# A two-layer graph network on one core: index loads ahead in layer 0, its messages spread and placed in parts, and layer 1's comparison on ScalarE

## The chip, the core and the metric

One core of a Trainium2 chip runs one launch. The metric is the device time of the launch in microseconds; of the kernel before three runs are shown.

## What is computed

100,000 nodes with 16 features, 50,000 edges sorted by their end node `dst`. Two layers; each normalises its input rows (layer norm, then max with 0) and adds its result to the input.

```
# layer 0: edge-conditioned convolution, mean over the edges of a node
h   = silu(edge_attr_8 @ W1 + b1)
We  = (h @ W2 + b2).reshape(-1, 16, 16)
msg = einsum('ei,eio->eo', x[src], We)
out = segment_sum(msg, dst) / max(count, 1) + x @ root + bias
out = layernorm(out) ; result silu(out + x)
# layer 1: attention over the edges of a node, for each of the 16x16 entries
w_m, w_a = (efeat @ W_msg + b_msg), (efeat @ W_attn + b_attn)
e1, e2   = w_m * feat[src], w_a * feat[src]
attn     = exp(e2 - segment_max(e2)) / segment_sum(exp(...))
ft       = segment_sum(e1 * attn).sum(axis=1)
```

## The kernel before

The edges are padded to 392 tiles of 128. A chunk is 8 tiles, 1024 edges; there are 49 chunks. Five instruction streams are written out by hand: SyncE (SP) for most DMA issues, GpSimd (POOL) for indirect DMAs, TensorE (PE), ScalarE (ACT) and VectorE (DVE). They wait for one another by semaphores, and each stream works strictly in its written order.

**Layer 0** works on pairs of chunks, four chunks to one turn of the loop; the first four and the last five chunks stand outside it. For chunk c (index i, pair q, chunk of the pair b):
- SP (`chunk`, L516) begins an even chunk with `load_pair` (L464: the source indices and the node rows of the pair two ahead, after a wait for `l0_hx`) and `load_split`. Then it issues, for the chunk before, eight stores of `acc` (`put`, L490, in parts of 3, 3 and 2 tiles; each reads its row number from memory, L496, before the DMA of L497), the edge load two chunks ahead (`load_edges`, L476, one buffer `ea8`), and `keep_msg` (L500).
- POOL (`gather`, L710) waits for the loads of the pair, index and node rows on one semaphore, and issues 16 indirect gathers of source rows (L720).
- PE (`chunk`, L834): `weights` 0 and 1 (L806, edge matrices, banks 0 and 1), `place_msg` parts 0 and 1 of chunk c - 1 (L816, one-hot times messages, banks 6 and 7), two transposes (L847), `weights` 2 and 3, `hidden` of chunk c + 1 (L826, banks 2 and 3), `place_msg` part 2 of chunk c - 1, and the product with the root matrix (L863, L864).
- ACT (`chunk`, L1064): copies the transposes (L1073), then for chunk c + 1 the Silu of `hidden` (L1029), then `one_hot` of chunk c: eight Squares (L1037) and one Relu over all (L1040), which releases `l0_hot`; then it copies the root product and does squares and casts.
- DVE (`even` and `odd` of `chunk`, L1541): four times `products` (L1464) and `sums` (L1475), between them `accumulate` of the eight tiles of chunk c - 1 (L1512), the layer norm of the next pair (`row_sums` L1530, `rows_less_mean` L1536, small steps, `rows_scaled` L1457), `places` (L1484), and at the end `spread` (L1495): messages times places into `mx`, 128x1024.

A placement of part p waits for `l0_mx` (spread), `l0_hot` and, for its bank, for accumulations: part 0 until the sixth tile of the chunk before is accumulated, part 2 until the third tile of its own chunk is.

Between the layers the nodes are worked on in blocks of 12 x 1024.

**Layer 1** works in slots of two tiles, four slots to a chunk, eight slots to a turn; 196 slots. In slot k each stream handles several stages of a pipeline for slots k, k-1, ... k-6:
- DVE: `En` (L1851, twice, edge weights times rows), `wv` (L1859, two inputs in SBUF), the running maxima (L1876, twice), in one of four slots the difference `dd` (L1892; elsewhere PE adds it by an identity product, L987, and ACT copies it, L1233), `at` (L1898, exponentials times reciprocals, two inputs in SBUF), the sums (L1904), the layer norm steps of the next chunk, and once per chunk `same_segment` (L1838): `Sm`, 128x1024, 1 where two edges have the same `dst`.
- ACT: `MT` (L1200), Ln and Exp of the denominator (L1206, L1208, into `lnd` and `Rd`), `asum` (L1214), `Lm` (L1220, `Sm` scaled by a column), `ex` (L1231, or L1228 after DVE's `dd`), `dd` (L1233).
- PE: edge weights (L942), transposes (L954, L965), denominator (L973), maxima back to the edges (L984), weighted sums (L995, banks 6 and 7 in turn).
- POOL: per chunk eight gathers of rows (L751) and eight scatters of results (L761).
- SP: four stores of rows per slot and, once per chunk, the loads of the next (L627 to L630).

## Time and profile before

| | |
|---|---|
| median of 3 runs | 2053.98 us (2051.32 to 2059.55) |
| the profiled execution, own time | 2041.2 us |
| its span | 2039.4 us, 38834 instructions |
| busy share PE, DVE, ACT, POOL | 78%, 84%, 57%, 60% |
| mean granted TensorE clock | 0.915 |

Shares of busy time are means over stages with different limits; layer 0 runs to some 705 us, the node blocks to some 890 us, layer 1 to some 1940 us. A row of busy time by stretches gives the stretch and its length, the busy time of PE, PE's weight loads, DVE, ACT and POOL with their instructions (x), the granted TensorE clock, the busy share of the DMA engines, and GB/s. A row of waits gives who waited for whom, the total in us, how many times, and the longest. In a row of a group of instructions the figures behind the bar are the busy time, the mean of one in ns, and the idle time of the engine just before them with what ended it. In a timeline the first figure is the start, the second the length; matmuls are pipelined, so a length holds the drain too.

### The profile page before, as it was taken

To read this page: it belongs to the slowest core of one execution; us is meant where nothing else is said; L and a number is where in the kernel's file an instruction comes from. 1 tells how busy PE (TensorE), PEld (TensorE's weight loads), DVE (VectorE), ACT (ScalarE), POOL (GpSimd) and SP (SyncE) were. 2 spreads that over 40 slices of the span, in tenths; PEclk is the share of its full clock that TensorE was granted. 3 is DMA by queue.
4 is the path that set the end of the run, shared out by engine and by line. 5 is a ranking of instruction groups with operands and counts; after the bars stand their busy time and mean duration, and the time that the engine had idled before them with its cause. 6 is when DMAs were issued, how large, how long until landed. Compare 5 with 4: busy or idle time off the path is not lost.

```text
span 2039.4 us, 38834 instructions
## 1 busy us (share of the span) xinstructions
PE 1587.1 (78%) x7660; PEld 1189.3 (58%) x7660; DVE 1717.4 (84%) x3437; ACT 1156.6 (57%) x2603; POOL 1214.2 (60%) x1196
## 2 busy tenths in 40 slices
PE   4577777777778579649999989899898988989811
PEld 2355455555555465237777777777777777777611
DVE  8897878878888679559999999999999999999752
ACT  1355445554445654127777777777777777777620
POOL 6665565555664000046777777777777777777531
PEclk8898988998888789769999999999999999999955
DMA  6633333333333433422222222222222222222165
GB/s 199 194 72 79 78 77 77 79 74 77 73 77 78 122 98 96 133 72 82 57 79 58 61 77 57 82 58 70 70 58 82 58 73 67 58 82 59 32 162 156
DMA packets 287579, 173.05 MB, mean 85 GB/s; under 512 B 103620, under 2 KB 269410, under 8 KB 287388
## 3 DMA queue, kind: packets, MB, share of 16 engines
q1 hardware_dynamic: 233892, 150.79, 25.2%
q0 software_dynamic: 38240, 9.70, 4.3%
q10 hardware_dynamic: 15354, 11.66, 1.7%
q14 instruction: 76, 0.62, 0.1%
q8 instruction: 17, 0.28, 0.1%
HBM read 104.79 MB, written 68.07 MB: 85 GB/s over the span
## 4 chain that ended last, share of the span: by engine, by line
issue 20%; POOL 17%; DVE 16%; SPq 15%; DMA 15%; PE 12%; ACT 3%; DVEq 1%; POOLq 0%; ACTq 0%
POOL arena L720 6%; POOL ft_tab L761 6%; DMA arena<-in_dst_dram 6%; POOL arena L751 4%; SPq L496 4%; SPq L497 3%; DMA out_dram<-arena 2%; DVE arena L1876 2%; SPq L657 2%; DMA ft_tab<-arena 1%; DVE arena L1851 1%; SPq L627 1%; DMA arena<-in_x_dram,arena 1%; DVE arena L1898 1%; PE psum L973 1%
## 5 line engine op out<-in xcount | busy, mean ns | idle before, releaser
L751 POOL DMA_INDIRECT arena<-x_tab,arena x392 | 377.7, 964 | 315.2 <-DMA arena<-in_src_cols_dram 196.6
L720 POOL DMA_INDIRECT arena<-in_x_dram,arena x392 | 396.9, 1013 | 253.8 <-DMA arena<-in_x_dram 126.7
L761 POOL DMA_INDIRECT ft_tab<-arena x392 | 421.9, 1076 | 134.9 <-issue 113.7
L1851 DVE TENSOR_TENSOR arena<-psum,arena 128x512 f32<-128x512 f32 x392 | 267.8, 684 | 24.1 <-PE psum L942 19.4
L984 PE MATMUL psum<-arena 128*128 128x256 f32 x784 | 236.9, 394 | 43.5 <-ACT arena L1200 43.4
L806 PE MATMUL psum<-w_sb,arena 128*128 128x256 f32 x784 | 223.1, 428 | 42.8 <-DVE arena L1464 39.2
L1876 DVE TENSOR_TENSOR_SCAN arena<-arena,psum 128x256 f32<-128x256 f32 x392 | 245.9, 669 | 0.0
L995 PE MATMUL psum<-arena 128*128 128x256 f32 x784 | 202.4, 381 | 5.3 <-DVE arena L1859 5.3
L942 PE MATMUL psum<-wstack,arena 99*128 99x512 bf16 x392 | 151.7, 388 | 67.2 <-DMA arena<-in_dst_dram 58.8
L806 PEld LDWEIGHTS psum<-w_sb,arena 128*128 128x128 f32 x784 | 157.4, 214 | 78.8 <-DVE arena L1464 50.1
L973 PE MATMUL psum<-arena 128*128 128x256 f32 x784 | 201.8, 380 | 0.0
L816 PE MATMUL psum<-arena 128*128 128x136 f32 x784 | 140.4, 332 | 77.4 <-DVE arena L1495 46.5
L816 PEld LDWEIGHTS psum<-arena 128*128 128x128 f32 x784 | 119.0, 225 | 139.2 <-issue 94.1
L984 PEld LDWEIGHTS psum<-arena 128*128 128x128 f32 x784 | 140.4, 190 | 99.6 <-ACT arena L1200 84.7
L1029 ACT ACTIVATE arena<-psum,b_sb 64x512 f32<-64x512 f32 x98 | 61.5, 676 | 206.0 <-PE psum L826 206.0
L987 PE MATMUL psum<-arena,ident_sb 128*128 128x256 f32 x588 | 174.9, 379 | 0.0
L1231 ACT ACTIVATE arena<-psum 128x512 f32<-128x512 f32 x147 | 87.5, 595 | 140.6 <-DVE arena L1898 132.2
L995 PEld LDWEIGHTS psum<-arena 128*128 128x128 f32 x784 | 149.1, 191 | 26.8 <-DVE arena L1859 6.5
L1904 DVE TENSOR_REDUCE arena<-arena 128x32 f32<-128x512 f32 x196 | 133.3, 680 | 34.2 <-DMA ft_tab<-arena 33.3
L1206 ACT ACTIVATE arena<-psum 128x512 f32<-128x512 f32 x196 | 117.2, 598 | 77.6 <-PE psum L973 77.1
L1512 DVE SCALAR_TENSOR_TENSOR arena<-arena,psum 128x136 f32<-128x136 f32 x391 | 136.4, 349 | 25.4 <-PE psum L816 21.4
L1464 DVE TENSOR_TENSOR arena<-psum,arena 128x512 f32<-128x512 f32 x196 | 134.2, 685 | 17.6 <-PE psum L806 17.2
(215 smaller groups left out, 3333.6 us busy)
## 6 DMA issues: line engine op xcount, KB each, us to landing
agg_tab<-arena SPq DMA_DIRECT2D x392, 68.0 KB
arena<-flag_tab SPq DMA_DIRECT2D x49, 512.0 KB
arena<-in_dst_dram SPq DMA_DIRECT2D x49, 512.0 KB
row_tab<-arena SPq DMA_DIRECT2D x784, 4.0 KB
agg_tab<-arena SPq DMA_DIRECT2D x4, 1666.0 KB, 12.8
arena<-agg_tab SPq DMA_DIRECT2D x8, 816.0 KB, 4.8
arena<-in_x_dram SPq DMA_DIRECT2D x50, 128.0 KB, 2.1
arena<-in_x_dram,arena POOLq DMA_INDIRECT x392
```

Of the source, the lines that this page charges most:

```text
L720: pool.indirect_dma_start(out=xin[q][:, b, t, :], out_offset=None, in_=x, in_offset=bass.IndirectOffsetOnAxis(ap=src0[q][:, b * CT + t:b * ...
L751: pool.indirect_dma_start(out=rows1[b][:, t, :], out_offset=None, in_=x1_tab, in_offset=bass.IndirectOffsetOnAxis(ap=src1[b][:, t:t + 1], ...
L761: pool.indirect_dma_start(out=ft_tab, out_offset=bass.IndirectOffsetOnAxis(ap=sc1[b][:, t:t + 1], axis=0), in_=fts[b][:, t, :], in_offset= ...
L806: ins = pe.matmul(bank[s % 2][0:P, k * W:(k + 1) * W], hid[b][:, t * P:(t + 1) * P], w2_sb[:, :], start=True, stop=True)
L816: ins = pe.matmul(bank[6 + (b + part) % 2][:, (t - 3 * part) * LM:(t - 3 * part + 1) * LM], hot[b][:, t, :], mx[b][:, t, :, :].rearrange(" ...
L942: pe.matmul(bank[t][0:P, :], stk[b][:, (2 * s + t) * P:(2 * s + t + 1) * P], wstack[:, :], start=True, stop=True).then_inc(l1_A, 1)
L973: ins = pe.matmul(bank[5][0:P, t * W:(t + 1) * W], Sm[b][:, 2 * s + t, :], ex[q][:, t, :], start=True, stop=True)
L984: ins = pe.matmul(bank[4][0:P, t * W:(t + 1) * W], Lm[b][:, 2 * s + t, :], MT[q][:, t, :], start=True, stop=alone)
L987: ins = pe.matmul(bank[4][0:P, t * W:(t + 1) * W], ident_sb[0:P, 0:P], En[(k - 2) % 8][:, t, 1, :], start=False, stop=True)
L995: ins = pe.matmul(bank[6 + q][0:P, t * W:(t + 1) * W], Sm[b][:, 2 * s + t, :], wv[q][:, t, :], start=True, stop=True)
L1851: V.tensor_tensor(En[k % 8][:, t, :, :].rearrange("p m (o i) -> p m o i", i=C), bank[t][0:P, :].rearrange("p (m o i) -> p m o i", m=2, i=C ...
L1876: ins = V.tensor_tensor_scan(Mx[q][:, h, :], flg[b][:, 2 * s * P:(2 * s + 2) * P], bank[2][:, h * 2 * P:(h + 1) * 2 * P], 0.0, ALU.min, AL ...
```

## The change

Layer 0: the source indices get a load of their own, `load_src`, three pairs ahead, and a semaphore `l0_src`; POOL's gather waits for that and for `l0_hx`; `ea8` gets two buffers; the edge load moves ahead of the puts; `spread` is done in halves and the messages are announced twice; PE places parts 1 and 2 of chunk c - 1 earlier and part 0 of chunk c in chunk c. Layer 1: ACT computes `apart` = (dst - dst')^2 and from it `Sm` and `Lm` by Relu; `same_segment` leaves DVE; `dst` is read as float from a new table; `Rd` and `at` lie in PSUM (banks 5 and 7), the weighted sums use bank 6 alone; DVE computes `dd` in two of four slots.

```
-DVE_SUB = (2,)
+DVE_SUB = (0, 2)
...
-        ea8 = carve(128, CE)
+        ea8 = [carve(128, CE) for _ in range(2)]
...
# SP
-                sp.dma_start(src0[q][:, 0:n * CT], src_cols[:, bass.ds(2 * g * CT, n * CT)]
-                             ).then_inc(first_src if isinstance(i, int) and g == 0 else l0_x[q], 16)
...
+            def load_src(i, q):
+
+                g = 2 * i + q
+                if later(i, g - 1):
+                    sp.wait_ge(l0_c, g - 1)
+                sp.dma_start(src0[q], src_cols[:, bass.ds(2 * g * CT, 2 * CT)]).then_inc(l0_src[q], 16)
...
-                if later(i, c):
-                    sp.wait_ge(l0_z, c)
-                sp.dma_start(ea8[0:K8, :], ea8T[:, bass.ds(c * CE, CE)]).then_inc(l0_in, 16)
+                if later(i, c - 1):
+                    sp.wait_ge(l0_z, c - 1)
+                sp.dma_start(ea8[b][0:K8, :], ea8T[:, bass.ds(c * CE, CE)]).then_inc(l0_in[b], 16)
...
+                if b == 1:
+                    p = after(i, q, 0, 6)
+                    if full or 2 * p[0] + p[1] < PAIRS:
+                        load_src(p[0], p[1])
...
-                if not first:
-                    for part in range(2):
-                        put(*before(i, q, b), part)
                 a = after(i, q, b, 2)
                 if full or 4 * a[0] + 2 * a[1] + a[2] < NCH:
                     load_edges(*a)
                 if not first:
-                    put(*before(i, q, b), 2)
+                    for part in range(3):
+                        put(*before(i, q, b), part)
                 keep_msg(i, q, b)
...
+                wait_pos(sp, l1_apart, 4 * (c - 1))
+                sp.sem_inc(l1_sp, 1)
...
# POOL
+                pool.wait_ge(l0_src[q], 16 * (i + 1))
                 pool.sem_inc(l0_gate, 1)
+                if later(i, 2 * i + q - 1):
+                    pool.wait_ge(l0_hx, 2 * i + q - 1)
+                    pool.sem_inc(l0_gate, 1)
...
# PE, place_msg
-                pe.wait_ge(l0_mx, c + 1)
+                pe.wait_ge(l0_mx, 2 * c + (1 if part == 0 else 2))
                 pe.wait_ge(l0_hot, c + 1)
                 wait_pos(pe, l0_acc, 8 * c + (-2, 0, 3)[part])
...
# PE, chunk
                 weights(i, q, b, 0)
                 weights(i, q, b, 1)
                 if not first:
-                    place_msg(c - 1, 1 - b, 0)
                     place_msg(c - 1, 1 - b, 1)
+                weights(i, q, b, 2)
+                if not first:
+                    place_msg(c - 1, 1 - b, 2)
...
                 ins.then_inc(l0_ht, 1)
-                weights(i, q, b, 2)
                 weights(i, q, b, 3)
                 if not last:
                     hidden(c + 1, 1 - b)
-                if not first:
-                    place_msg(c - 1, 1 - b, 2)
+                place_msg(c, b, 0)
                 pe.wait_ge(l0_htc, c + 1)
...
# PE, layer 1
-                    wait_pos(pe, l1_ln, n)
+                    wait_pos(pe, l1_at, n)
+                    pe.wait_ge(l1_S, n + 1)
...
-                    wait_pos(pe, l1_ac, n - 1)
+                    wait_pos(pe, l1_ac, n)
                     for t in range(2):
-                        ins = pe.matmul(bank[6 + q][0:P, t * W:(t + 1) * W], Sm[b][:, 2 * s + t, :], wv[q][:, t, :],
+                        ins = pe.matmul(bank[6][0:P, t * W:(t + 1) * W], Sm[b][:, 2 * s + t, :], wv[q][:, t, :],
...
# ACT, layer 1
-                    nc.scalar.activation(Rd[q], lnd[q], ACT.Exp, scale=-1.0).then_inc(l1_R, 1)
+                    nc.scalar.activation(both(bank[5][0:P, :]), lnd[q], ACT.Exp, scale=-1.0).then_inc(l1_R, 1)
...
-                    act.wait_ge(l1_S, 2 * i + (k - 1) // 4 + 1)
+                    act.wait_ge(l1_apart, n + 1)
+                    wait_pos(act, l1_F, n - 7)
+                    nc.scalar.activation(Sm[b][:, 2 * s:2 * s + 2, :], apart[q], ACT.Relu, bias=1.0, scale=-1.0).then_inc(l1_S, 1)
                     wait_pos(act, l1_B, n - 7)
-                    for t in range(2 * s, 2 * s + 2):
-                        ins = nc.scalar.activation(Lm[b][:, t, :], Sm[b][:, t, :], ACT.Copy,
-                                                   scale=dc1[b][:, 1, t:t + 1])
+                    for t in range(2):
+                        ins = nc.scalar.activation(Lm[b][:, 2 * s + t, :], apart[q][:, t, :], ACT.Relu,
+                                                   bias=dc1[b][:, 1, 2 * s + t:2 * s + t + 1],
+                                                   scale=dc1[b][:, 2, 2 * s + t:2 * s + t + 1])
...
+                    for t in range(2):
+                        ins = nc.scalar.activation(apart[q][:, t, :], dsb[b][:, (2 * s + t) * P:(2 * s + t + 1) * P], ACT.Square,
+                                                   bias=dc1[b][:, 0, 2 * s + t:2 * s + t + 1], scale=-1.0)
+                    ins.then_inc(l1_apart, 1)
...
# DVE, layer 0: spread(i, q, b, k, after) works on half k, waits for l0_msg 2 * c + k + 1; half 0 stands
# ahead of sums 3, half 1 where spread stood; places stands behind products 0; sums 1 and 3 release l0_msg
...
# DVE, layer 1
-                        V.tensor_tensor(wv[q5], at, En[(k - 5) % 8][:, :, 0, :], ALU.mult).then_inc(l1_w, 1)
+                        V.tensor_tensor(wv[q5], both(bank[7][0:P, :]), En[(k - 5) % 8][:, :, 0, :], ALU.mult).then_inc(l1_w, 1)
...
-                    V.tensor_tensor(at, ex[q], Rd[q], ALU.mult).then_inc(l1_at, 1)
+                    V.tensor_tensor(both(bank[7][0:P, :]), ex[q], both(bank[5][0:P, :]), ALU.mult).then_inc(l1_at, 1)
...
+                V.tensor_scalar(dc1[b][:, 2, :], dc1[b][:, 1, :], -1.0, None, ALU.mult).then_inc(l1_dc, 1)
...
-                if valid(i, k) and k % 4 == 0:
-                    same_segment(i, k // 4)
```

## Rows read from the trace of the kernel before

**Rows 1.** Busy time by stage: layer 0's loop and tail, layer 1.

```profile
100.00:640.00 540.00, 420.48 (x1801) 286.37 (x1800) 441.05 (x1009) 262.32 (x646) 321.81 (x320) 0.90 0.33 77
1000.00:1850.00 850.00, 766.48 (x4020) 614.34 (x4020) 799.52 (x1607) 616.57 (x1366) 654.46 (x642) 1.00 0.23 68
```

**Rows 2.** Everything that SP waited for, 120 to 640 us.

```profile
SPq L496 <- DVE arena L1512: 0.7, 1, 0.7
```

**Rows 3.** Timeline of DVE, first products of chunks 4 and 48.

```profile
99.78 0.69 DVE L1464 TENSOR_TENSOR arena<-psum,arena 128x512 f32<-128x512 f32 x1 [1.21 <-PE psum L806]
...
681.59 0.68 DVE L1464 TENSOR_TENSOR arena<-psum,arena 128x512 f32<-128x512 f32 x1
```

**Rows 4.** Groups of instructions, 120 to 640 us, DVE's row sums.

```profile
L1530 DVE TENSOR_REDUCE arena<-arena 128x48 f32<-128x768 f32 x19 | 18.1, 953 | 54.1 <-DMA arena<-in_x_dram,arena 54.1
```

**Rows 5.** Groups of instructions on POOL, 1000 to 1850 us.

```profile
L761 POOL DMA_INDIRECT ft_tab<-arena x321 | 347.7, 1083 | 97.8 <-issue 93.6 <-DMA arena<-in_src_cols_dram 4.3
L751 POOL DMA_INDIRECT arena<-x_tab,arena x321 | 307.7, 959 | 97.8 <-issue 97.2 <-DVE arena L1904 0.6
```

**Rows 6.** Groups of instructions on DVE, 1000 to 1850 us.

```profile
L1904 DVE TENSOR_REDUCE arena<-arena 128x32 f32<-128x512 f32 x160 | 108.8, 680 | 27.4 <-DMA ft_tab<-arena 27.4
L1838 DVE TENSOR_TENSOR arena<-arena 128x1024 f32<-128x1024 int32 x40 | 48.6, 1216 | 0.0
L1892 DVE TENSOR_TENSOR arena<-arena,psum 128x512 f32<-128x512 f32 x41 | 27.9, 680 | 0.0
...
L1813 DVE TENSOR_SCALAR arena<-arena 128x8 f32<-128x8 f32 x41 | 9.7, 237 | 0.0
```

**Rows 7.** Timeline of PE and ACT around one chunk end in layer 0.

```profile
405.02 2.21 PE L816 MATMUL psum<-arena 128*128 128x136 f32 x12 [1.94 <-DVE arena L1495]
...
407.45 2.84 PE L806 MATMUL psum<-w_sb,arena 128*128 128x256 f32 x8
...
410.22 1.93 PE L826 MATMUL psum<-arena,w_sb 128*64 128x512 f32 x4
...
412.27 1.25 ACT L1029 ACTIVATE arena<-psum,b_sb 64x512 f32<-64x512 f32 x2 [4.15 <-PE psum L826]
...
412.65 0.38 PE L863 MATMUL psum<-root_sb,arena 128*128 128x128 f32 x2
...
413.70 1.99 PE L806 MATMUL psum<-w_sb,arena 128*128 128x256 f32 x8
...
415.89 1.06 ACT L1040 ACTIVATE arena<-arena 128x1024 f32<-128x1024 f32 x1
...
417.20 1.65 PE L816 MATMUL psum<-arena 128*128 128x136 f32 x12 [1.51 <-DVE arena L1512]
...
418.91 1.89 PE L806 MATMUL psum<-w_sb,arena 128*128 128x256 f32 x8
```

**Rows 8.** Timeline of DVE: first product and third accumulation, an odd and an even chunk.

```profile
405.07 0.68 DVE L1464 TENSOR_TENSOR arena<-psum,arena 128x512 f32<-128x512 f32 x1
...
410.12 0.35 DVE L1512 SCALAR_TENSOR_TENSOR arena<-arena,psum 128x136 f32<-128x136 f32 x1
...
416.94 0.68 DVE L1464 TENSOR_TENSOR arena<-psum,arena 128x512 f32<-128x512 f32 x1
...
420.68 0.35 DVE L1512 SCALAR_TENSOR_TENSOR arena<-arena,psum 128x136 f32<-128x136 f32 x1
```

**Rows 9.** Busy time in a stretch of 10 us, layer 0.

```profile
405.00:415.00 10.00, 9.98 (x42) 7.33 (x43) 9.50 (x28) 3.53 (x10) 7.56 (x9) 0.83 0.38 86
```

**Rows 10.** Timeline of DVE and POOL at 1464 us, layer 1.

```profile
1464.08 0.69 DVE L1859 TENSOR_TENSOR arena<-arena 128x512 f32<-128x512 f32 x1
1464.12 1.49 POOL L761 DMA_INDIRECT ft_tab<-arena  x1 [0.30 <-issue]
...
1465.91 0.97 POOL L761 DMA_INDIRECT ft_tab<-arena  x1 [0.30 <-issue]
```

**Rows 11.** Groups of instructions, 120 to 640 us, PE's placements.

```profile
L816 PE MATMUL psum<-arena 128*128 128x136 f32 x624 | 112.9, 334 | 61.7 <-DVE arena L1495 35.8 <-ACT arena L1040 18.4 <-DVE arena L1512 7.6
```

More of the change, by code:

```diff
@@ L223, in gnn_kernel @@
         flg = [carve(128, CE) for _ in range(2)]
-        dsb = [carve(P, CE, I32) for _ in range(2)]
-        dc1 = [carve(P, 2 * CT).rearrange("p (k t) -> p k t", k=2) for _ in range(2)]
+        dsb = [carve(P, CE) for _ in range(2)]
+        dc1 = [carve(P, 3 * CT).rearrange("p (k t) -> p k t", k=3) for _ in range(2)]
         sc1 = [carve(P, CT, I32) for _ in range(2)]
@@ L235, in gnn_kernel @@
         lnd = [carve(P, 2 * W).rearrange("p (t w) -> p t w", t=2) for _ in range(2)]
-        Rd = [carve(P, 2 * W).rearrange("p (t w) -> p t w", t=2) for _ in range(2)]
-        at = carve(P, 2 * W).rearrange("p (t w) -> p t w", t=2)
         wv = [carve(P, 2 * W).rearrange("p (t w) -> p t w", t=2) for _ in range(2)]
         asum = [carve(P, 2 * W) for _ in range(2)]
+        apart = [carve(P, 2 * P).rearrange("p (t e) -> p t e", t=2) for _ in range(2)]
+        place[0] = max(place[0], base1 + 20 * ENDS + 2 * EG * C + 3 * NN * C)
         fts = [carve(P, CT * C).rearrange("p (t c) -> p t c", t=CT) for _ in range(2)]
@@ L371, in gnn_kernel @@
         l1_S = sem("l1_S")
+        l1_apart = sem("l1_apart")
+        l1_dc = sem("l1_dc")
         l1_L = sem("l1_L")
@@ L550, in _ @@
             load_edges(0, 0, 1)
+            load_src(0, 1)
             load_pair(0, 1)
@@ L629, in load1 @@
                 sp.dma_start(flg[b], bcast_rows(flag_tab[bass.ds(c * CE, CE)], 128, CE)).then_inc(l1_in[b], 16)
-                sp.dma_start(dsb[b], bcast_rows(dst[bass.ds(c * CE, CE)], P, CE)).then_inc(l1_in[b], 16)
+                sp.dma_start(dsb[b], bcast_rows(dst_tab[bass.ds(c * CE, CE)], P, CE)).then_inc(l1_in[b], 16)
             def load_idx(i, k):
@@ L821, in hidden @@
             def hidden(c, b):
-                pe.wait_ge(l0_in, 16 * (c + 1))
+                pe.wait_ge(l0_in[b], 8 * (c - b) + 16)
                 wait_pos(pe, l0_h, c)
                 for k in range(2):
-                    ins = pe.matmul(bank[2 + k][0:HID, 0:CE // 2], w1_sb[:, :], ea8[:, k * CE // 2:(k + 1) * CE // 2],
+                    ins = pe.matmul(bank[2 + k][0:HID, 0:CE // 2], w1_sb[:, :], ea8[b][:, k * CE // 2:(k + 1) * CE // 2],
                                     start=True, stop=True)
@@ L877, in _ @@
                 chunk(c // 4, c // 2 % 2, c % 2, last=(c == NCH - 1))
-            for part in range(3):
+            for part in range(1, 3):
                 place_msg(NCH - 1, (NCH - 1) % 2, part)
@@ L1102, in _ @@
             act.dma_start(flag_tab.rearrange("(p n) -> p n", p=FP), dq).then_inc(s_flagst, 16)
+            act.wait_ge(s_flag, 2)
+            act.dma_start(dst_tab.rearrange("(p n) -> p n", p=FP), dn.bitcast(F32)).then_inc(s_flagst, 16)
             for dst_ap, src_ap in (
@@ L1297, in wide @@
                 return a.rearrange("p (n a) -> p n a", a=1).broadcast_to([P, rows, C])
-            V.memset(ea8, 0.0)
+            V.memset(ea8[0], 0.0)
+            V.memset(ea8[1], 0.0)
             V.memset(w1_sb[:, :], 0.0)
@@ L1488, in places, with spread @@
                                             ALU.is_equal))
-            def spread(i, q, b, after):
-                c = 4 * i + 2 * q + b
+            def spread(i, q, b, k, after):
+                c, n = 4 * i + 2 * q + b, slice(k * CT // 2, (k + 1) * CT // 2)
                 dve.wait_ge(s_dve, after)
-                dve.wait_ge(l0_msg, c + 1)
-                V.tensor_tensor(mx[b][:, :, :, 0:C], mx[b][:, :, :, C:C + 1].broadcast_to([P, CT, NL, C]),
-                                msg[b].rearrange("p t (l c) -> p t l c", l=1).broadcast_to([P, CT, NL, C]), ALU.mult
-                                ).then_inc(l0_mx, 1)
+                dve.wait_ge(l0_msg, 2 * c + k + 1)
+                V.tensor_tensor(mx[b][:, n, :, 0:C], mx[b][:, n, :, C:C + 1].broadcast_to([P, CT // 2, NL, C]),
+                                msg[b][:, n, :].rearrange("p t (l c) -> p t l c", l=1)
+                                .broadcast_to([P, CT // 2, NL, C]), ALU.mult).then_inc(l0_mx, 1)
             def accumulate(i, q, b, t):
@@ L1552, in even @@
                     products(i, q, b, 0)
+                    here = places(i, q, b)
                     sums(i, q, b, 0)
@@ L1567, in even @@
                     running(4)
-                    here = places(i, q, b)
+                    spread(i, q, b, 0, here)
                     sums(i, q, b, 3)
@@ L1573, in even @@
                     running(6)
-                    spread(i, q, b, here)
+                    spread(i, q, b, 1, here)
                     running(7)
@@ L1578, in odd @@
                     products(i, q, b, 0)
+                    here = places(i, q, b)
                     if ln:
@@ L1603, in odd @@
                     running(4)
-                    here = places(i, q, b)
+                    spread(i, q, b, 0, here)
                     if ln:
@@ L1614, in odd @@
                         rows_scaled(*nxt, m)
-                    spread(i, q, b, here)
+                    spread(i, q, b, 1, here)
                     running(7)
@@ L1997 @@
     sent = {
-        "x": padded(a["x"], N, 0), "src_cols": padded(a["src"], E, 0).reshape(T, P).T, "dst": dst,
+        "x": padded(a["x"], N, 0), "src_cols": padded(a["src"], E + CE, 0).reshape(T + CT, P).T, "dst": dst,
         "dst_cols": dst_tiles.T, "dst_after": after.T,
```

44 lines of the change are left out of this document (23 added, 21 removed).

## The prediction

> **What bounds the kernel now.** I read the stages first, since one share of busy time over both layers hides two different limits [rows 1]. In layer 0 no engine is full: over 540 us VectorE (DVE) is busy 82% and TensorE (PE) 78%. In layer 1 DVE is busy 94%, PE 90%, ScalarE (ACT) 73%, GpSimd (POOL) 77%.
>
> In layer 0 the next view is the waits of the queues. SP waited 0.7 us in 520 us [rows 2]: its instruction stream, above all the eight puts of a chunk with a row number read ahead of each, is full. It takes 13.2 us per chunk: the first product of chunk 4 starts at 99.78 and that of chunk 48 at 681.59 [rows 3], so 581.8 us for 44 chunks, 26.45 us for a pair. DVE's wait for the gathered rows, 54.1 us in 19 pairs [rows 4], 2.8 us per pair, is a result of SP's lateness: POOL's gather waits for loads that SP issues after the puts. Whatever shortens the gather alone leaves SP's stream as long as before.
>
> In layer 1 the group rows of POOL are decisive. 321 scatters of 1083 ns and 321 gathers of 959 ns, each with some 0.305 us of "issue" behind it and almost no wait for anybody [rows 5]: 8 x 1.388 + 8 x 1.264 = 21.2 us per chunk, which is the 850 us over 40 chunks. POOL is the bound, although its busy share is 77%. DVE waits 27.4 us for POOL's scatters before L1904 [rows 6].
>
> **Layer 0, loads.** The index load, one per pair, moves a chunk and more ahead and gets a wait of its own; no SP instruction goes away, one or two register operations per pair come. Its wait, for the row centring one pair back, has long passed there, so nothing is held behind it; the edge load moves ahead of the puts, and with two buffers its wait is looser. The gather now starts when `rows_scaled` frees the buffer, so DVE's 2.8 us wait goes, but SP stays: alone this is worth nothing in the loop (nothing to +3 us). In the last five chunks, where SP is not full, it may be worth 3 us. I take -3. The second `ea8` buffer costs one memset at the start, under waits for the first loads, and the float copy of `dst` 0.4 us: nothing.
>
> **Layer 0, spread in two parts.** The same 1024 elements in two instructions: about 0.14 us more of DVE per chunk, beside other work.
>
> **Layer 0, the first three tiles in the same chunk.** This is the step that I expect to decide. `place_msg(c, b, 0)` now stands on PE after `hidden(c + 1)` and before the root product of chunk c and `weights(c + 1, 0)`. It waits for `l0_hot` of chunk c. ACT makes that hot matrix only after the Silu of `hidden(c + 1)`. In the rows [rows 7]: `hidden` starts at 410.22, Silu at 412.27, the Relu that ends the hot matrix runs 415.89 to 416.95. So 6.73 us pass from the start of `hidden` to the hot matrix. Before, PE did the root product (412.65) and the next weights (413.70) inside this time, and DVE found them ready. Now both are queued behind the waiting placement, and DVE's first product of chunk c + 1 behind them. And `hidden` itself now stands behind part 2 of the previous chunk's placement, which waits for DVE's third accumulation. That closes a ring around every chunk. [...]
> - hot ready to first placement 0.25 (416.95 to 417.20); three tiles 0.75 (six and the transposes take 417.20 to 418.91, 1.71, of which I give a tile 0.25 and the transposes 0.2); root product 1.05 (412.65 to 413.70); the first weights to DVE's product 1.1 (half of the 1.99 us for two sets, and a semaphore) [rows 7];
> - DVE from its first product to the end of the third accumulation: even chunk 416.94 to 421.03, odd chunk 405.07 to 410.47 [rows 8], with a gap of some 0.2 us taken out in each and 0.14 us for `places` put in: 4.0 and 5.3;
> - then to the start of `hidden` 1.9: semaphore 0.2, two tiles 0.5, transposes 0.2, one set of weights 1.0 (half of 1.89) [rows 7];
> - `hidden`, Silu, hot matrix 6.73.
>
> Outside DVE this is 11.8 us; even 15.8, odd 17.1, a pair 32.9 us against 26.45.
>
> PE stands idle for about 5 us in each turn of this ring. [...] I take 1.5: 35.9 us per pair. Then SP, at 26.45, is no bound, and the ring is.
>
> Sum for layer 0: 22 pairs x (35.9 - 26.45) = +208; the chunks before the fourth, partly under DVE's setup work, +5; the tail -3. **+210 us**, with bounds +144 (no clock loss: 142 + 5 - 3) and +276 (twice the loss).
>
> **Layer 1, what leaves DVE.** `same_segment`, 1.22 us per chunk, goes; one addition like L1892 comes, 0.68 us, and one multiplication of 128x8, 0.2 us [rows 6]. DVE's 19.99 us of work per chunk (799.5 us in 40) becomes about 19.65. Alone this is worth nothing while POOL needs 21.2.
>
> **Layer 1, what it does to POOL.** The scatter that starts 0.04 us behind DVE's L1859, which has two SBUF inputs, takes 1.49 us; the one behind it 0.97 [rows 10]. The mean of 1083 ns is above 970 by 0.11 us, 0.9 us per chunk of eight. The change gives `wv` and `at` an input in PSUM and takes `same_segment` away, which were the large DVE instructions with both inputs in SBUF. I take it that most of the lengthening goes: 0.75 us per chunk of 0.9, for the 44 chunks in which POOL is full, -33 us; bounds 0 and -40. [...]
>
> **Layer 1, what covers the rest.** DVE writes `at` into PSUM, which no row shows: between 0, as the PSUM reader L1892 is no slower than others, and 0.1 us each, 0.4 per chunk, 18 us in all; I take 0, under POOL's time. ACT gets eight Squares of 128x128 (2.4 us, from the end of Silu at 413.52 to 415.89) and four Relus of 128x256 (1.1 to 1.5 us) [rows 7], and loses one copy: +3.3 us per chunk against 5.8 us idle (233 of 850 us) [rows 1]. If that cover were gone, ACT would set the pace with nothing gained. PE loses four products by the identity per chunk; its third sum now waits for ACT's copy out of the one bank 6, under PE's 2.1 us idle per chunk. The denominator product waits for `at` of the slot before, which DVE has ended while PE still does transposes. SP's loads of the next chunk get a wait for ACT's Squares of the chunk before the last, which is older than the waits that stand there.
>
> **Sum.** +210 - 33 = +177 us. Against the profiled execution's 2041.2 that is 2218; its time lies 13 us under the median of the runs, 2054, and I forecast for the median: **2231 us**.
>
> **Rivals.**
> 1. The clock does not fall further. Ring 32.9 per pair: 2054 + 142 + 5 - 3 - 33 = 2165. For it: in layer 1 the clock is 1.00 at a busy share of 90%; against it [rows 9]. Chance 0.15.
> 2. The ring as forecast, and layer 1 gains nothing, as ACT or the PSUM writes take POOL's place: 2264 to 2282; or twice the clock loss, 2297. Together 0.15.
> 3. Other side: the placement finds its hot matrix ready, so PE is not held, SP stays the bound of layer 0 and only layer 1 moves: 2054 - 33 - 3 = 2018. Its place is `place_msg(c, b, 0)`; it decides if the ring is under SP's 26.45 us, so if 3.2 us per chunk of my terms were not in series. Against it: 61.7 us of PE's waits before L816 already have DVE L1495 and ACT L1040 behind them [rows 11], in the old order with more time. Chance 0.10.
> 4. The ring is real but much of it overlaps, layer 0 loses 30 to 80 us: 2050 to 2100. Chance 0.05.
> My forecast 0.55.
>
> **Numbers.** The range 2135 to 2300 holds the forecast with its clock bounds, rival 1 and rival 2; outside are rivals 3 and 4. A measurement of this kernel tells about 0.5%, 10 us, from no change. Faster 0.10 (rival 3), within 0.03 (part of rival 4), slower 0.87.
>
> **What would show it.** Right: DVE's first products 18 us apart in layer 0, an idle of DVE before L1464 of 4 us per chunk released by PE, PE's placement waiting for ACT L1040, SP waiting for DVE, no wait before the row sums L1530, clock under 0.85; in layer 1 scatters near 0.98 us and 20.4 us per chunk. Wrong: SP still without waits in layer 0, or scatters of 1.49 us with the PSUM operands.

## The result, and the profile after

The changed kernel takes 2311.4 us (median of 4 runs, 2307.9 to 2312.9) against 2054.1 us: ratio 1.126, 95% interval 1.122 to 1.129. I had forecast 2231 us with a range up to 2300, so the direction was right, and the size lies outside the range. The profiled execution has a span of 2310.4 us at a granted clock of 0.863.

Layer 0 first. Busy time by stretches (columns as in [rows 1]): layer 0's loop, layer 1, and 6 us around one end of a chunk, of the kernel after:

```profile
100.00:640.00 540.00, 354.58 (x1256) 250.17 (x1256) 319.15 (x761) 189.71 (x460) 225.79 (x227) 0.77 0.24 55
1250.00:2100.00 850.00, 747.68 (x3861) 578.17 (x3860) 791.53 (x1650) 759.83 (x1813) 621.91 (x644) 1.00 0.25 68
581.00:587.00 6.00, 6.00 (x19) 4.78 (x20) 0.81 (x3) 1.72 (x4) 1.89 (x2) 0.50 0.32 57
```

In the loop of layer 0 DVE works 59% of the time instead of 82%, and the granted clock is 0.77 instead of 0.90. In the last row it is 0.50, half of full speed.

SP's waits, 120 to 640 us, of the kernel after, and the first products of chunks 4 and 48:

```profile
SPq L504 <- DVE arena L1547: 154.3, 52, 6.7
```

```profile
116.35 0.69 DVE L1499 TENSOR_TENSOR arena<-psum,arena 128x512 f32<-128x512 f32 x1 [1.11 <-PE psum L821]
...
945.25 0.69 DVE L1499 TENSOR_TENSOR arena<-psum,arena 128x512 f32<-128x512 f32 x1 [6.46 <-PE psum L821]
```

SP waited 0.7 us before [rows 2] and is no longer the bound. A pair of chunks takes 828.9 / 22 = 37.7 us against 26.45 [rows 3]. Where the time stands is in the timeline of PE, ACT and DVE at one end of a chunk, kernel after (to be laid beside [rows 7]):

```profile
573.89 1.93 PE L841 MATMUL psum<-arena,w_sb 128*64 128x512 f32 x4
...
575.94 1.26 ACT L1045 ACTIVATE arena<-psum,b_sb 64x512 f32<-64x512 f32 x2 [2.43 <-PE psum L841]
...
577.09 2.44 ACT L1053 ACTIVATE arena<-count_sb,arena 128x128 f32<-128x128 f32 x8
...
579.56 1.06 ACT L1056 ACTIVATE arena<-arena 128x1024 f32<-128x1024 f32 x1
...
580.85 1.72 PE L831 MATMUL psum<-arena 128*128 128x136 f32 x6 [5.03 <-ACT arena L1056]
...
582.37 0.63 PE L878 MATMUL psum<-root_sb,arena 128*128 128x128 f32 x2
...
584.08 3.78 PE L821 MATMUL psum<-w_sb,arena 128*128 128x256 f32 x8
...
586.19 0.69 DVE L1499 TENSOR_TENSOR arena<-psum,arena 128x512 f32<-128x512 f32 x1 [7.72 <-PE psum L821]
```

`hidden` (L841), Silu, Squares and Relu pass in series, 573.89 to 580.62, with PE idle for 5.03 us; then the placement, the root product and the weights (x8 in 3.78 us against 1.99 us in [rows 7]), and DVE's product 7.72 us late.

Layer 1, POOL's and PE's groups of instructions, 1250 to 2100 us, kernel after:

```profile
L776 POOL DMA_INDIRECT ft_tab<-arena x320 | 313.6, 980 | 97.5 <-issue 96.0 <-DMA arena<-in_src_cols_dram 1.5
L766 POOL DMA_INDIRECT arena<-x_tab,arena x324 | 308.5, 952 | 133.0 <-issue 105.6 <-DMA arena<-in_src_cols_dram 25.8 <-DVE arena L1935 1.5
...
L1011 PE MATMUL psum<-arena 128*128 128x256 f32 x644 | 177.9, 399 | 98.9 <-ACT arena L1231 98.9
```

The scatters fell from 1083 to 980 ns [rows 5] and POOL now waits 25.8 us for indices, so it isn't full any more. But PE waits 98.9 us in 161 slots for ACT's copy out of bank 6. One slot of the timeline, kernel after:

```profile
1503.69 1.03 PE L989 MATMUL psum<-arena 128*128 128x256 f32 x4
...
1504.84 0.60 ACT L1223 ACTIVATE arena<-psum 128x512 f32<-128x512 f32 x1 [0.25 <-PE psum L989]
1505.47 0.60 ACT L1225 ACTIVATE psum<-arena 128x512 f32<-128x512 f32 x1
...
1506.00 0.58 ACT L1231 ACTIVATE arena<-psum 128x512 f32<-128x512 f32 x1
...
1506.73 1.10 PE L1011 MATMUL psum<-arena 128*128 128x256 f32 x4 [0.95 <-ACT arena L1231]
...
1508.98 1.03 PE L989 MATMUL psum<-arena 128*128 128x256 f32 x4
```

Denominator (L989), Ln, Exp, the copy of the third sum (L1231), the next third sum (L1011, 0.95 us late), and PE's stages behind it up to the next denominator: 5.3 us from one denominator to the next. The chunks of layer 1 take 21.04 us (1009.7 us from the first to the last) against 21.08 (1011.7).

By the two profiled executions the 271 us between them divide so; the middle column is the prediction's:

| | forecast | measured |
|---|---|---|
| 22 pairs of layer 0, 26.45 us each before | +208 | 22 x (37.68 - 26.45) = +247 |
| chunks 0 to 3 | +5 | 116.3 - 99.8 = +17 |
| from chunk 48 to the first `En` | -3 | 212.9 - 208.0 = +5 |
| chunks of layer 1 | -33 | 1009.7 - 1011.7 = -2 |
| from the last chunk to the end | 0 | 142.6 - 138.1 = +4.5 |
| sum | +177 | +271 |

The medians differ by 257 us, not 271: by their own times the profiled execution of before lay 13 us under its median, and that of after 1 us over.

### The profile page after: what moved, and what is told of

Its sections match the earlier page's. It is cut to its first block, busy times and chain, and to the rows that moved or that the text cites. A ratio compares the mean times of both kernels' runs of the same rounds, so it can differ in the third digit from the quotient of the medians.

```text
span 2310.4 us, 39428 instructions
## 1 busy us (share of the span) xinstructions
PE 1666.4 (72%) x7464; PEld 1230.3 (53%) x7464; DVE 1711.3 (74%) x3537; ACT 1334.3 (58%) x3142; POOL 1165.0 (50%) x1196
## 4 chain that ended last, share of the span: by engine, by line
PE 49%; ACT 20%; issue 12%; DVE 10%; DMA 5%; SPq 1%; ACTq 1%; POOL 1%; DVEq 1%; POOLq 0%
PE psum L1011 8%; PE psum L821 7%; PE psum L989 7%; PE psum L831 5%; ACT arena L1053 5%; ACT arena L1223 5%; ACT arena L1231 5%; PE psum L841 4%; PE psum L957 3%; PE psum L969 3%; PE psum L980 3%; PE psum L878 2%; ACT arena L1056 2%; DMA out_dram<-arena 2%; DMA arena<-dst_tab 2%
## 5 line engine op out<-in xcount | busy, mean ns | idle before, releaser
L735 POOL DMA_INDIRECT arena<-in_x_dram,arena x392 | 390.2, 995 | 481.7 <-DVE arena L1492 341.3
L776 POOL DMA_INDIRECT ft_tab<-arena x392 | 383.8, 979 | 142.0 <-issue 116.7
L831 PE MATMUL psum<-arena 128*128 128x136 f32 x784 | 177.5, 379 | 315.0 <-ACT arena L1056 239.9
L831 PEld LDWEIGHTS psum<-arena 128*128 128x128 f32 x784 | 154.1, 269 | 383.0 <-issue 303.4
L1011 PE MATMUL psum<-arena 128*128 128x256 f32 x784 | 216.4, 398 | 121.3 <-ACT arena L1231 121.2
L821 PE MATMUL psum<-w_sb,arena 128*128 128x256 f32 x784 | 283.8, 513 | 20.4 <-DVE arena L1499 17.0
L1011 PEld LDWEIGHTS psum<-arena 128*128 128x128 f32 x784 | 132.8, 189 | 204.7 <-issue 162.8
L821 PEld LDWEIGHTS psum<-w_sb,arena 128*128 128x128 f32 x784 | 194.2, 266 | 60.9 <-DVE arena L1499 18.2
L989 PE MATMUL psum<-arena 128*128 128x256 f32 x784 | 201.8, 380 | 0.1
L1089 ACT ACTIVATE arena<-psum 128x256 f32<-128x256 f32 x49 | 18.8, 383 | 282.3 <-PE psum L864 190.5
L1223 ACT ACTIVATE arena<-psum 128x512 f32<-128x512 f32 x196 | 117.0, 597 | 100.4 <-PE psum L989 98.6
L1239 ACT ACTIVATE arena<-arena 128x128 f32<-128x128 f32 x392 | 169.8, 482 | 0.0
L1000 PEld LDWEIGHTS psum<-arena 128*128 128x128 f32 x784 | 143.3, 190 | 38.3 <-ACT arena L1218 18.7
L1929 DVE TENSOR_TENSOR psum<-arena,psum 128x512 f32<-128x512 f32 x196 | 135.3, 690 | 5.9 <-ACT psum L1225 5.7
L989 PEld LDWEIGHTS psum<-arena 128*128 128x128 f32 x784 | 133.8, 190 | 10.5 <-issue 0.3
```

What stands on the lines that cost most here:

```text
L735: pool.indirect_dma_start(out=xin[q][:, b, t, :], out_offset=None, in_=x, in_offset=bass.IndirectOffsetOnAxis(ap=src0[q][:, b * CT + t:b * ...
L776: pool.indirect_dma_start(out=ft_tab, out_offset=bass.IndirectOffsetOnAxis(ap=sc1[b][:, t:t + 1], axis=0), in_=fts[b][:, t, :], in_offset= ...
L821: ins = pe.matmul(bank[s % 2][0:P, k * W:(k + 1) * W], hid[b][:, t * P:(t + 1) * P], w2_sb[:, :], start=True, stop=True)
L831: ins = pe.matmul(bank[6 + (b + part) % 2][:, (t - 3 * part) * LM:(t - 3 * part + 1) * LM], hot[b][:, t, :], mx[b][:, t, :, :].rearrange(" ...
L989: ins = pe.matmul(bank[5][0:P, t * W:(t + 1) * W], Sm[b][:, 2 * s + t, :], ex[q][:, t, :], start=True, stop=True)
L1000: ins = pe.matmul(bank[4][0:P, t * W:(t + 1) * W], Lm[b][:, 2 * s + t, :], MT[q][:, t, :], start=True, stop=alone)
```

## The experiments

There are two theories to test. In layer 0: the first placement, put in its own chunk, closes a ring over ACT's hot matrix, and what exceeds my 32.9 us is TensorE's clock. In layer 1: the single bank 6 closes a second ring that takes what POOL gives. "Pair" and "chunk" below are measured as above, from first products to first products; ratios are to runs of the kernel before on the same chip.

**PE's old order.** The three parts of chunk c - 1 go back to where they stood; everything else of the change stays.

```
                 weights(i, q, b, 1)
                 if not first:
+                    place_msg(c - 1, 1 - b, 0)
                     place_msg(c - 1, 1 - b, 1)
-                weights(i, q, b, 2)
-                if not first:
-                    place_msg(c - 1, 1 - b, 2)
...
-                place_msg(c, b, 0)
+                if not first:
+                    place_msg(c - 1, 1 - b, 2)
...
-            for part in range(1, 3):
+            for part in range(3):
                 place_msg(NCH - 1, (NCH - 1) % 2, part)
```

> The changed kernel with TensorE's order of the message products as before (all three parts of chunk c placed in chunk c+1); loads ahead, the spread in two parts and the whole of layer 1 stay changed. Theory A (the first part placed in its own chunk makes a ring with ScalarE's position matrix): without it a pair of chunks of layer 0 costs what SyncE's queue allows, 26.4 us, instead of 37.7; 22 pairs x 11.3 = 248 us less, and some 12 us less in the early chunks: 2311 - 260 = about 2050 us, granted clock of layer 0 back above 0.9, SyncE without waits. Rival B (the second spread instruction on VectorE or the loads' new places lengthen the chunk): at least 2280 us and the pair above 36 us.

Measured: 2043.3 us, ratio 0.994 (0.992 to 0.996); pair 26.16 us, granted clock 0.95 between 100 and 640 us, and SP's waits between 120 and 650 us sum to 0.3 us. The order of PE alone holds the whole loss of layer 0, and its absence even shows a small gain. Rival B fell.

**The hot matrix first.** PE's new order stays; only ACT's order is changed.

```
# ACT, chunk
+                one_hot(c, b)
                 act.wait_ge(l0_ht, c + 1)
...
                     hidden(c + 1, 1 - b)
-                one_hot(c, b)
```

> The changed kernel with ScalarE making the position matrix of chunk c before the copy of the transposed rows and the Silu of chunk c+1; TensorE's new order stays. Theory A: the first part then no longer waits for the Relu (5.0 us a chunk now), the ring opens, and the pair falls to between 26.4 us (SyncE's queue) and 30 us (the Silu of the next chunk is now some 3.5 us later and may hold the next chunk's weights): 2311 - 22 x (7.7 to 11.3) = 2062 to 2140 us. Rival B (not the position matrix but the spread itself, or VectorE's own work, is what the first part waits for): within 20 us of 2311.

Measured: 2057.5 us, ratio 1.000 (0.999 to 1.002), pair 26.7 us, a little under theory A's 2062 to 2140. PE's placement group, 120 to 560 us, and SP's waits in the same stretch, of this kernel:

```profile
L831 PE MATMUL psum<-arena 128*128 128x136 f32 x534 | 88.1, 299 | 111.4 <-DVE arena L1547 111.3
```

```profile
SPq L504 <- DVE arena L1547: 3.5, 3, 1.8
```

ACT has gone from the releasers, although ACT, PE and DVE do the same work; the first placement is in its own chunk and costs nothing. The pair is again about what SP's stream allows (SP waited 3.5 us in 440), so I take PE's waits for DVE to come from there, which is not isolated. In any case it is the hot matrix that the ring runs through, and not the early placement as such.

**PE kept busy, three doses.** Products of the identity whose result is never read, in PE's idle time. First six; then `range(20)`; then twenty, and eight more ahead of part 2 (the second piece of the diff, in the third kernel alone):

```
                     hidden(c + 1, 1 - b)
+                pe.wait_ge(l0_prod, 4 * c + 3)
+                for _ in range(6):
+                    pe.matmul(bank[0][:, 0:P], ident_sb[:, :], ident_sb[:, 0:P], start=True, stop=True)
                 place_msg(c, b, 0)
...
                 if not first:
+                    pe.wait_ge(l0_prod, 4 * c + 2)
+                    for _ in range(8):
+                        pe.matmul(bank[1][:, 0:P], ident_sb[:, :], ident_sb[:, 0:P], start=True, stop=True)
                     place_msg(c - 1, 1 - b, 2)
```

> The changed kernel with six extra 128-column products of the identity (their result is never read) between the hidden products of chunk c+1 and the first part of chunk c, where TensorE waits 5 us. It changes nothing but TensorE's idle time. If the excess over my forecast of the ring is clock (place, root and first weights of a chunk took 5.3 us at the lowered clock against 2.9 us at full): the granted clock of layer 0 rises from 0.78 to above 0.9 and the pair falls from 37.7 to 33 to 34 us: 2311 - 22 x 4 = about 2215 us. If the clock isn't what costs there: clock up and time within 10 us of 2311, or longer by the extra products, up to 22 x 2 x 1 us = 2355.

> As the kernel with six extra products, but with twenty, since six took only 1.6 us of the 5.1 us that TensorE waits for the Relu and the granted clock still read 0.50 from the first part on (pair 37.6 us). Twenty last 4.4 us at the rate of the six (0.11 us a pass, two passes each). Theory A (the excess over my forecast is the lowered clock, and the idle stretch before it lowers it): the granted clock in the stretch of the first part, root and next weights is above 0.9, the pair falls to 33 to 34 us, the time to 2311 - 22 x 4 = about 2220 us. Rival B (the clock is up but the ring is as long, since something else ends last): 2300 us or more with a granted clock above 0.9. If the clock stays at 0.5 there, nothing is decided.

> As the kernel with twenty extra products, and eight more (0.9 us) ahead of the third part, where TensorE still waits 1.8 to 3.0 us for VectorE and the granted clock fell once more in every other chunk. With twenty the pair was 34.7 us at a granted clock of 0.94, against 37.7 and my 32.9 at full clock. Theory A (the ring at full clock is the 32.9 us that I worked out, and what is left of the excess is the clock that still falls): pair 33.0 to 33.9 us, granted clock above 0.97, 2236 - 22 x (0.8 to 1.7) = 2200 to 2220 us. Rival B (the ring at full clock is about 34.7 us, and I sized it 1.8 us too short): pair 34.4 to 34.8 us, 2230 to 2240 us, whatever the clock.

| extra products a chunk | ratio (interval) | pair | chunk 4 starts | granted clock 200 to 800 us |
|---|---|---|---|---|
| none | 1.126 (1.122 to 1.129) | 37.68 | 116.3 | 0.77 |
| 6 | 1.122 (1.118 to 1.125) | 37.61 | 115.3 | 0.82 |
| 20 | 1.093 (1.091 to 1.094) | 34.68 | 109.0 | 0.94 |
| 20 + 8 | 1.071 (1.069 to 1.074) | 32.91 | 108.2 | 1.00 |

Six decided nothing, though 2305 us lies in the other theory's range: its condition, a raised clock, was not met where the ring works. The products ended at some 577 us; the granted clock read 0.93 from 577 to 580 us, where TensorE waited, and 0.50 from 580 to 586, where it worked. With twenty the pair came out at 34.68 us, above theory A's 33 to 34 and far from rival B's 2300 us. Whether the rest was clock or a ring longer than my 32.9 us, the third kernel settled: 32.91 us at a clock of 1.00, just under theory A's range. Its busy time in a stretch that answers to the 6 us shown above, and the timeline of PE and DVE there (the extra products are L876):

```profile
566.00:572.00 6.00, 5.73 (x35) 4.93 (x36) 2.72 (x6) 1.03 (x4) 4.63 (x5) 1.00 0.31 54
```

```profile
561.17 4.73 PE L876 MATMUL psum<-ident_sb 128*128 128x128 f32 x40
566.27 0.96 PE L831 MATMUL psum<-arena 128*128 128x136 f32 x6 [0.37 <-ACT arena L1062]
567.07 0.38 PE L884 MATMUL psum<-root_sb,arena 128*128 128x128 f32 x2
...
568.11 1.99 PE L821 MATMUL psum<-w_sb,arena 128*128 128x256 f32 x8
...
569.28 0.69 DVE L1505 TENSOR_TENSOR arena<-psum,arena 128x512 f32<-128x512 f32 x1 [4.32 <-PE psum L821]
```

From the placement to the weights pass 1.84 us instead of 3.23, and the eight weight products take 1.99 us instead of 3.78; from the placement to DVE's product pass 3.01 us instead of 5.34. The placement still waits for the same Relu: the ring is there, at its full-clock length. Even chunks take 15.87 us and odd ones 17.07 on the mean, 32.9 a pair, as I had worked out. Work that nobody reads made the kernel 5% faster than without it: 117 us by the spans, 105 of them in the 22 pairs and 8 in the first chunks. Behind TensorE's wait for the Relu, the placement, the root product and the first weights ran at a granted clock of 0.50 where the wait was 5.03 us (none) or 3.50 us (six), and at 1.00 where it was 0.38 us (20) or 0.37 us (20 + 8). So the long waits cost the work behind them as well. With six the mean clock rose from 0.77 to 0.82 and the pair stayed.

**The layer 1 part alone, on the kernel before** (comparison on ACT, operands in PSUM, one bank for the third sum, subtraction in two of four slots):

> The kernel before with the layer 1 part of the change alone (ScalarE's comparison, the quotient and the product in PSUM banks, the third sum in one bank, the extra subtraction on VectorE). Theory A (the bank-6 ring takes back nearly all of what the shorter indirect DMAs give): 21.0 us a chunk against 21.1, 2054 - 4 in layer 1, and some us more at its end: 2045 to 2058 us. My forecast's own theory (POOL is the bound and gains 33 us, whatever happened in layer 0): 2021 us.

Measured: 2044.3 us, ratio 0.998 (0.997 to 0.999), chunk 20.92 us. Theory A holds (it had 2045 to 2058 us): the part as written is worth 3 to 4 us, and not 33.

**ACT's copy of the third sum ahead of Ln and Exp**, in the changed kernel:

```
# ACT, slot
+                if valid(i, k - 6):
+                    n, q = 8 * i + k - 6, (k - 6) % 2
...
+                    nc.scalar.activation(asum[q], bank[6][0:P, :], ACT.Copy).then_inc(l1_ac, 1)
                 if valid(i, k - 4):
                     n, q = 8 * i + k - 4, k % 2
...
-                if valid(i, k - 6):
-                    n, q = 8 * i + k - 6, (k - 6) % 2
...
```

> The changed kernel with ScalarE's copy of the third sum (out of bank 6) ahead of the Ln and Exp of the denominator in each slot of layer 1. Theory A (the one bank 6 closes a ring denominator, Ln, Exp, copy, third sum, rows of the next denominator of 5.2 us a slot, which took what the shorter indirect DMAs give): the ring opens, and a chunk of layer 1 goes from 21.05 us to what POOL's queue allows, 21.2 us of before less 8 x (1083 - 980) ns = 20.4 us: 48 x 0.65 = 31 us less, 2280 us (2275 to 2290). Rival B (ScalarE or VectorE is full, or the DMAs are no shorter in sum): 2305 to 2315 us.

Measured: ratio 1.103 (1.100 to 1.106), 2267.2 us, 44 us less than the changed kernel and more than theory A expected; chunk 20.26 us, so 37 of the 40.6 us between the spans lie in layer 1's chunks. Most of the rest, 4 us, lies between the last chunk and the end (138.4 us, against 142.6 in the changed kernel and 138.1 before). PE's third sum (L1011) and POOL's groups, 1250 to 2100 us, of this kernel:

```profile
L1011 PE MATMUL psum<-arena 128*128 128x256 f32 x669 | 171.9, 379 | 0.0
```

```profile
L776 POOL DMA_INDIRECT ft_tab<-arena x333 | 326.4, 980 | 101.5 <-issue 98.4 <-DMA arena<-in_src_cols_dram 3.0
L766 POOL DMA_INDIRECT arena<-x_tab,arena x333 | 317.3, 953 | 105.7 <-issue 102.8 <-DMA arena<-in_src_cols_dram 2.9
```

PE's 98.9 us of waiting are gone, and POOL is full again: 326.4 + 317.3 + 98.4 + 102.8 = 845 of 850 us. So the shorter indirect DMAs are worth (21.08 - 20.26) x 48 = 39 us, and the ring had taken 37 of them.

**Two banks again.** The third sum goes back to banks 6 and 7 and `at` back to SBUF, so `wv` again reads two SBUF operands:

```
-                    wait_pos(pe, l1_ac, n)
+                    wait_pos(pe, l1_ac, n - 1)
...
-                        ins = pe.matmul(bank[6][0:P, ...
+                        ins = pe.matmul(bank[6 + q][0:P, ...
...
-                        V.tensor_tensor(wv[q5], both(bank[7][0:P, :]), En[(k - 5) % 8][:, :, 0, :], ALU.mult)
+                        V.tensor_tensor(wv[q5], at, En[(k - 5) % 8][:, :, 0, :], ALU.mult)
...
-                    V.tensor_tensor(both(bank[7][0:P, :]), ex[q], both(bank[5][0:P, :]), ALU.mult)
+                    V.tensor_tensor(at, ex[q], both(bank[5][0:P, :]), ALU.mult)
```

> The changed kernel with the third sum back in two banks (6 and 7) and the product of quotient back in SBUF, so that one VectorE instruction a step (the one that makes the weights times values) again reads two SBUF operands. Theory A (the ring through the one bank took the gain; of the longer indirect DMAs only the share of this one instruction comes back): a chunk of layer 1 of 20.4 to 20.8 us, 2283 to 2300 us, indirect stores between 980 and 1083 ns. Rival B (the longer DMAs come back in full): 21.1 us, 2311 us. Rival C (the ring is not the bank but the place of the copy in ScalarE's order): no wait of TensorE for the copy falls away, 2305 us or more with the stores at 980 ns.

Measured: 2287.7 us, ratio 1.118 (1.116 to 1.119), chunk 20.58 us, as theory A expected. POOL's groups, 1250 to 2100 us:

```profile
L777 POOL DMA_INDIRECT ft_tab<-arena x328 | 332.9, 1015 | 99.9 <-issue 95.1 <-DMA arena<-in_src_cols_dram 4.9
L767 POOL DMA_INDIRECT arena<-x_tab,arena x328 | 317.4, 968 | 100.0 <-issue 98.4 <-DVE arena L1936 1.5
```

The ring opens with the second bank too, with ACT's order untouched. One DVE instruction a slot with two inputs in SBUF brings 35 ns back to each scatter and 15 to each gather. The gathers do not follow the number of such instructions, though: 959 ns before [rows 5], 968 here, 953 with none.

**The loads ahead alone, on the kernel before:**

> The kernel before with the loads a chunk ahead alone (two edge buffers, index loads of their own, edge loads ahead of all puts); layer 1, the spread and TensorE's order as before. Theory A (SyncE's queue is full in layer 0, so an earlier load brings nothing): 26.4 us a pair, 2051 to 2057 us. Rival B (the waits for loads that stand in the trace of before are on the path): a pair of 26.1 us or less, 2040 to 2049 us, which would be most of what the kernel with TensorE's old order (2043 us) has gained.

Measured: 2037.6 us, ratio 0.995 (0.994 to 0.996), pair 25.94 us. That is rival B's pair: the loads ahead are worth 10 us, and theory A is wrong in its conclusion. Its premise stands: SP's waits sum to 0.3 us in the 530 us from 120, and SP's stream kept its pace. SP's stores of the messages of chunks 7 and 43, and DVE's first products of chunks 8 and 44, first before, then with the loads ahead:

```profile
146.74 0.68 DVE L1464 TENSOR_TENSOR arena<-psum,arena 128x512 f32<-128x512 f32 x1
153.91 0.38 SPq L504 DMA_DIRECT2D msg_tab<-arena  x1
...
632.12 0.69 DVE L1464 TENSOR_TENSOR arena<-psum,arena 128x512 f32<-128x512 f32 x1
637.50 0.38 SPq L504 DMA_DIRECT2D msg_tab<-arena  x1
```

```profile
148.59 0.68 DVE L1475 TENSOR_TENSOR arena<-psum,arena 128x512 f32<-128x512 f32 x1
155.01 0.38 SPq L509 DMA_DIRECT2D msg_tab<-arena  x1
...
625.08 0.68 DVE L1475 TENSOR_TENSOR arena<-psum,arena 128x512 f32<-128x512 f32 x1
637.41 0.38 SPq L509 DMA_DIRECT2D msg_tab<-arena  x1
```

From one store to the other, 18 pairs, SP takes 483.6 us before and 482.4 with the loads ahead: 26.87 and 26.80 us a pair. What changed is DVE's lead over SP. At the first store it was 7.2 and 6.4 us, at the second 5.4 and 12.3. Before, DVE waited for the gathered rows, which wait for SP's loads [rows 4]; with the loads ahead that wait is gone, and from 120 to 640 us DVE waits for SP's stores of the messages instead:

```profile
DVE arena L1486 <- DMA msg_tab<-arena: 50.8, 35, 3.2
```

So the gain is a lead taken once, and not something won in every pair: of the 11.2 us between chunks 4 and 48, 7.2 lie between chunks 8 and 12 (55.6 and 48.4 us) and 2.7 between 44 and 48 (49.5 and 46.8).

**Both rings opened**, PE's old order and ACT's copy first together; **and the same with the spread in one instruction** as before:

> The changed kernel with both rings opened: TensorE's order of the message products as before, and ScalarE's copy of the third sum ahead of the Ln and Exp. If the two are apart, it is the kernel with the old order (ratio 0.994) less what the copy's place gave (44 us by the times, 37 us in the chunks of layer 1): a ratio of 0.973 to 0.977, 2000 to 2006 us beside 2054 of before. If the faster layer 0 leaves layer 1 other conditions: above 0.985.

> The kernel before with the loads ahead and the changed layer 1, with ScalarE's copy of the third sum first, and the spread in one instruction as before. Against the kernel with both rings opened it differs by the split of the spread alone. Loads ahead alone read 25.94 us a pair, with the split spread 26.16 us. If the split costs what these two say: a ratio 0.002 to 0.003 below that kernel's, about 0.972. If it is worth nothing either way: within 0.0015 of it.

Measured: ratio 0.975 (0.973 to 0.977), 2000.0 us, and 0.974 (0.971 to 0.976), 1994.4 us. The parts are apart: 2310.4 less the 268.1 and the 40.6 us that each edit took alone gives 2001.7, and the span is 2001.0. On the split the intervals overlap, so whether it costs anything stays open. The pairs read 26.26 and 26.01 us, and SP's stream, between the same two stores as above, 27.15 and 26.85 us a pair; a small cost there is likely, and not shown.

**SP's queue relieved.** As the kernel with both rings opened, but `load_edges` and `keep_msg` are issued from ACT's queue:

```
# ACT, chunk
                     hidden(c + 1, 1 - b)
+                a = after(i, q, b, 2)
+                if not isinstance(i, int) or 4 * a[0] + 2 * a[1] + a[2] < NCH:
+                    load_edges(*a)
                 one_hot(c, b)
...
                     cast(i, q, 0)
+                keep_msg(i, q, b)
# SP, chunk: both calls taken out
```

> As the kernel with both rings opened, and SyncE's queue relieved in layer 0: the edge loads and the message stores are issued from ScalarE's queue. Theory A (SyncE's queue is the bound of layer 0 once TensorE's order is as before): two of its ten steps a chunk go, with the gaps ahead of the puts behind them some 2 us of 13.1, so the pair falls from 26.2 us to 23 to 24.5 us: 22 x 1.7 to 3.2 = 37 to 70 us less than without, a ratio of 0.94 to 0.957. Rival B (the wait of TensorE for ScalarE's position matrix or the products on VectorE are as near): pair above 25.5 us, a ratio above 0.967.

Measured: 1909.8 us, ratio 0.931 (0.929 to 0.933), pair 22.3 us; more than theory A expected. Busy time from 100 to 560 us, and SP's waits from 120 to 560 us, of this kernel:

```profile
100.00:560.00 460.00, 385.69 (x1830) 257.34 (x1828) 449.00 (x1067) 266.11 (x656) 326.86 (x325) 0.99 0.40 91
```

```profile
SPq L504 <- DVE arena L1564: 1.5, 3, 1.0
```

SP's stream was the bound of layer 0, and two of its steps a chunk taken away shorten a chunk by 2.0 us, a pair from 26.26 to 22.3. Now DVE is busy 98% of that stretch. This kernel beats both.

## Why the prediction was wrong, point by point

**The bound of layer 0 before: right.** SP's full stream [rows 2] held it; the kernel with relief shows it.

**The ring: right, and its full-clock length too.** The hot matrix order opened it, and at a granted clock of 1.00 a pair takes 32.91 us against my 32.9, an even chunk 15.87 against 15.8 and an odd one 17.07 against 17.1. PE's terms in my sum come from the kernel before, 410 to 421 us, where the granted clock read 1.00 too. So the agreement is not one of the sum alone.

**The clock: the mis-sized term.** I took 1.5 us per chunk from [rows 7, 9], where TensorE had been idle for 1.94 us: twelve placements 2.21 us against 1.65, eight weight products 2.84 against 1.89. The clock of 0.83 there is a mean, of 0.50 from 406 to 409 us and 1.00 from 410 us on, so only part of the work behind ran slow. In the ring TensorE was idle for 5 us every chunk, and the placement, the root product and the first weights ran at 0.50 (in 35 of 37 chunk ends between 200 and 900 us; 0.52 and 0.53 in the other two). The loss is (37.68 - 32.91) / 2 = 2.4 us per chunk, 22 x 4.8 = 105 us instead of 66: 39 us of the misfit. Nearly all of it lies between the placement and DVE's next product, 5.34 us against 3.01. The loss lies inside my bound of twice the loss, as I had named but not chosen. In the first chunks another 8 us are clock, which I left out; +17 came for +5.

**Layer 1's gain: the step that failed.** Both parts of it came: with an input of `wv` and `at` in PSUM and `same_segment` gone the scatters take 980 ns instead of 1083, and that is worth 39 us where POOL is the bound, 0.82 us per chunk; my 0.75 was an estimate, and 40 us my bound. The scatters went with the DVE instructions that have two inputs in SBUF: 1083 ns with `wv`, `at` and `same_segment`, 1015 with `wv` alone, 980 with none. Why such an instruction lengthens them, no run shows. What failed is the sentence that PE's wait for the copy out of bank 6 lies "under PE's 2.1 us idle per chunk". I compared a wait with idle time and did not follow the chain: the copy stands on ACT behind Ln and Exp, these wait for the denominator, and the next denominator stands on PE behind the third sum. That series takes some 5.3 us in the slot shown and comes four times a chunk; on the mean a chunk takes 21.04 us instead of 20.26. It cost 31 us of the misfit, and some 4 us more behind the last chunk. Of the signs that I had named, scatters near 0.98 us came, and 20.4 us per chunk did not.

**"Loads ahead alone worth nothing in the loop": wrong.** The whole gave 10 us, where I had put 3 for the last chunks and nothing for the loop. That SP's stream stays as long was right (26.87 and 26.80 us a pair); that nothing else could change in a loop bound by it was not, as DVE may run further ahead of it. It is hidden in the changed kernel, where the ring is the bound.

**The cost of the rest.** The float copy of `dst` (0.42 us, once), DVE's writes into PSUM (690 ns a piece against 681 before) and ACT's added work cost nothing that these runs can tell. The split spread takes two instructions of 687 ns for one of 1219, 0.155 us a chunk more against my 0.14; what it costs the kernel stays open. From chunk 48 to the first `En` came +5 us for -3: that stretch reads 208.0 us before, 209.8 with the layer 1 part alone and 211.6 with the loads alone, and why is open.

**The sum.** By the spans 94 us are missing between +177 and +271: 39 of the clock in the pairs, 31 in the chunks of layer 1, 12 in the first chunks, 8 behind chunk 48 and 4.5 behind the last chunk. By the medians it is 80 us, 2311 against 2231, as the two profiled executions lay 14 us further apart than the medians.

Of the rivals, "the ring is real and layer 1 gains nothing" (2264 to 2282) was the nearest, and "twice the clock loss" (2297) was taken as its alternative; nearly both came together. I had no case for that, and so the range ended at 2300.

## What to carry to other kernels

Where an instruction is moved on an in-order engine, follow what it waits for until you come back to the engine: a wait that seems covered by idle time is not, if the chain that ends it begins behind the waiting instruction. Both rings here were opened by a change of order on ACT alone, so look at the order of the engine that makes the awaited thing before giving up the move. And when a forecast opens an idle stretch of TensorE in every iteration, take the price of the work behind it from rows that follow an idle stretch as long (here 5 us, and the work behind it all at a granted clock of 0.50), not from a milder place.

## What was not expected of the hardware

- Filling TensorE's idle time with unread products gave 117 us. Of the 5.1 us in each chunk, 1.6 us of filling gave nothing (pair 37.61), 4.7 us gave 3.0 us of a pair, and the second gap another 1.8. Between these doses nothing was run.
- A put that reads its row number takes SP's stream 1.2 us, of which the issue of the DMA is 0.33; some 0.9 us pass ahead of each. With the loads ahead, eight in a row:

```profile
412.24 0.35 SPq L486 DMA_DIRECT2D arena<-in_ea8T_dram  x1
413.68 9.09 SPq L502 DMA_DIRECT2D agg_tab<-arena  x8
```
